# Experts with gate and up weights held by tile, and two products moved ahead of a sum in the scans

### What does this kernel compute?

```python
# experts: 8 of them, one chosen per token, hidden width 512
idx = argmax(x_ @ router.T)
y  = down[idx] @ (silu(gate[idx] @ x_) * (up[idx] @ x_))      # per token
ys = (silu(x_ @ w_gate_s.T) * (x_ @ w_up_s.T)) @ w_down_s.T    # shared
out = y + ys
# state-space layer, 16 states
x_in, res = split(x @ in_proj_w.T + in_proj_b)
xc = silu(causal_conv(x_in, conv_w) + conv_b)
delta, Bp, Cp = split(xc @ x_proj_w.T + x_proj_b)
delta = softplus(delta @ dt_proj_w.T + dt_proj_b)
h[t] = exp(delta[t] * A) * h[t-1] + delta[t] * Bp[t] * xc[t]
y = ((h * Cp).sum(states) + xc * D_param) * silu(res)
out = y @ out_proj_w.T + out_proj_b + (x @ skip_proj_w.T + skip_proj_b)
```

### Which lines change?

The gate and up weights are no longer all in SBUF. The down weights of all eight experts still are; gate and up (1 MB for an expert) are fetched for each tile into one of three buffers, by a DMA whose source is chosen by a register of SyncE. In `gate_up` the weights become the stationary operand, in blocks of 128x128, and the turned tokens the moving one, so that the hidden values come out turned: the four transposes of `turn_hidden` and the ScalarE copy `hidden` go, and VectorE writes the product straight into what `down` reads. The later loads of the last layer's weights stand in the same SyncE loop as the tile loads. In the scans, in chunk 4, the skip product's second half and the turn of the group after next stand ahead of the sum of chunk 3 instead of behind it. The declarations of semaphores, and two semaphores made one, are left out below.

```diff
@@ -35,6 +35,7 @@
 WORK = 9472
 FREE_RAW = 4
 GATHERED_FIRST, IN_FLIGHT = 18, 4
+HELD = 3
 NEG = -1e30
 UP, GATE, DOWN, EW = 0, KT * HID, 2 * KT * HID, 2 * KT * HID + HT * D
 STATES, TAPS, RANK = 16, 4, 64
...
@@ -222,11 +223,12 @@
         tile_expert = sb("tile_expert", [1, ETILES], I32)
         xg_work = pl.take((D,))
         at_map = pl.at
+        down_w = view(arena, 0, (EXPERTS * HT * D,))
+        held_w = [view(arena, EXPERTS * HT * D + n * DOWN, (DOWN,)) for n in range(HELD)]
         xgT = [pl.take((KT, ETILE)) for _ in range(2)]
         e_gate = [pl.take((HID,)) for _ in range(2)]
         logitsT = e_gate[0][:, 0:4 * S]
-        e_h = [pl.take((HID,)) for _ in range(2)]
-        e_hT = pl.take((HT, ETILE))
+        e_hT = [pl.take((HT, ETILE)) for _ in range(2)]
         e_y = [pl.take((D,)) for _ in range(2)]
         w_int = [pl.take((D // 2,), FP).bitcast(BF16) for _ in range(2)]
         slot_token = sb("slot_token", [P, ETILES], I32)
...
@@ -408,7 +409,7 @@
 
             sp.wait_ge(tokback_ps, B // 2)
             for e in range(EXPERTS):
-                sp.dma_start(arena[:, e * EW:(e + 1) * EW], a["ex_w"][e]).then_inc(experts_in, 16)
+                sp.dma_start(down_w[:, e * HT * D:(e + 1) * HT * D], a["ex_w"][e][:, DOWN:EW]).then_inc(experts_in, 16)
             for n in range(B // 4):
                 sp.wait_ge(xn2_ready, 4 * n + 4)
                 theirs = rows_in[4 * n * S:4 * (n + 1) * S].rearrange("(b s) d -> s b d", s=S)
...
@@ -418,6 +419,15 @@
             sp.wait_ge(rows_out, 16 * (B // 2))
             sp.wait_ge(xn2T_ps, B)
             sp.dma_start(raw_gu[:, 0:FREE_RAW, :], a["f_gate"][:, 0:FREE_RAW, :]).then_inc(ffn_in, 16)
+            def load_weights(j):
+                e = sp.value_load(tile_expert[0:1, j:j + 1], min_val=0, max_val=EXPERTS - 1)
+                if j >= HELD:
+                    sp.wait_ge(eup_ps, j - HELD + 1)
+                sp.dma_start(held_w[j % HELD], a["ex_w"][bass.ds(e, 1), :, 0:DOWN].rearrange("o p w -> p (o w)")).then_inc(held_in[j % HELD], 16)
+
+            sp.wait_ge(slots_ready, 2)
+            for j in range(HELD):
+                load_weights(j)
             sp.wait_ge(sdown_ps, 8)
             for dst, name in ((in_w, "in_w"), (in_b, "in_b"), (conv_w, "conv_w"), (conv_b, "conv_b"), (rank_w, "rank_w"),
                               (rank_b, "rank_b"), (bc_w, "bc_w"), (bc_b, "bc_b"), (dt_w, "dt_w"), (dt_b, "dt_b"),
...
@@ -425,10 +435,13 @@
                 sp.dma_start(dst, a[name]).then_inc(ssm_in, 16)
             sp.dma_start(raw_d, a["f_down"]).then_inc(ffn_d_in, 16)
             sp.dma_start(a_neg, a["a_log"].broadcast_to([P, STATES])).then_inc(ssm_in, 16)
-            for w in range(FREE_RAW, 2 * FT):
-                sp.wait_ge(xgT_ps, IN_GUQ + w - FREE_RAW + 1)
-                sp.wait_ge(ffn_in, 16 * (w - FREE_RAW + 1))
-                sp.dma_start(raw_gu[:, w, :], a[("f_gate", "f_up")[w // FT]][:, w % FT, :]).then_inc(ffn_in, 16)
+            for j in range(HELD, ETILES):
+                load_weights(j)
+                w = j - HELD + 1
+                if FREE_RAW <= w < 2 * FT:
+                    sp.wait_ge(xgT_ps, IN_GUQ + w - FREE_RAW + 1)
+                    sp.wait_ge(ffn_in, 16 * (w - FREE_RAW + 1))
+                    sp.dma_start(raw_gu[:, w, :], a[("f_gate", "f_up")[w // FT]][:, w % FT, :]).then_inc(ffn_in, 16)
             sp.wait_ge(wq_ready, 2 * FT)
             for par in range(2):
                 sp.wait_ge(ey_out[par], 16 * (ETILES // 2))
...
@@ -669,10 +682,6 @@
                 act.wait_ge(egate_ps, j + 1)
                 act.activation(e_gate[par], ps[:, 3 - 2 * par, :], ACT.Silu).then_inc(egate_ready, 1)
 
-            def hidden(j):
-                act.wait_ge(ehT_ps, j + 1)
-                act.activation(e_hT, ps[:, 5, :].rearrange("p (m s) -> p m s", m=HT), ACT.Copy).then_inc(ehT_ready, 1)
-
             for j, bank in enumerate(FIRST_TURNS):
                 act.wait_ge(xgT_ps, j + 1)
                 act.activation(xgT[j], ps[:, bank, 0:KT * ETILE].rearrange("p (k s) -> p k s", k=KT), ACT.Copy).then_inc(xgT_ready, 1)
...
@@ -680,7 +689,6 @@
 
             def step(j, par, weights):
                 gate(j + 1, 1 - par)
-                hidden(j)
                 turn(j + 2, par)
                 if weights:
                     act_weights(act, j - 4)
...
@@ -696,8 +704,6 @@
             for j in range(4 + 2 * FT, ETILES - 2):
                 step(j, j % 2, False)
             gate(ETILES - 1, 1)
-            hidden(ETILES - 2)
-            hidden(ETILES - 1)
 
         def act_weights(act, w):
             act.wait_ge(wqT_ps, w + 1)
...
@@ -1124,7 +1130,7 @@
             def hidden(j, par):
                 dve.wait_ge(egate_ready, j + 1)
                 dve.wait_ge(eup_ps, j + 1)
-                dve.tensor_tensor(e_h[par], ps[:, 4 - 2 * par, :], e_gate[par], ALU.mult).then_inc(eh_ready, 1)
+                dve.tensor_tensor(e_hT[par].rearrange("p m s -> p (m s)"), ps[:, 4 - 2 * par, :], e_gate[par], ALU.mult).then_inc(eh_ready, 1)
 
             def answer(j, par):
                 dve.wait_ge(ey_ps, j + 1)
...
@@ -1657,33 +1663,25 @@
                     last = pe.transpose(ps[:, 0, k * ETILE:(k + 1) * ETILE], xg(j)[:, k * P:(k + 1) * P], ident)
                 last.then_inc(xgT_ps, 1)
 
-            def gate_up(j, par, j_before=None):
-
-                e = expert(j)
+            def gate_up(j, par):
+
                 pe.wait_ge(xgT_ready, j + 1)
+                pe.wait_ge(held_in[j % HELD], 16 * (j // HELD) + 16)
                 for bank, at, done in ((3 - 2 * par, GATE, egate_ps), (4 - 2 * par, UP, eup_ps)):
-                    for k in range(KT):
-                        last = pe.matmul(ps[:, bank, :], xgT[par][:, k, :], arena[:, bass.ds(e * EW + at + k * HID, HID)],
-                                         start=k == 0, stop=k == KT - 1)
+                    for m in range(HT):
+                        for k in range(KT):
+                            held = held_w[j % HELD][:, at + k * HID + m * P:at + k * HID + (m + 1) * P]
+                            last = pe.matmul(ps[:, bank, m * ETILE:(m + 1) * ETILE], held, xgT[par][:, k, :], start=k == 0, stop=k == KT - 1,
+                                             skip_group_check=True)
                     last.then_inc(done, 1)
-                    if at == GATE and j_before is not None:
-                        e_before = expert(j_before)
-                        turn_hidden(j_before, 1 - par)
-                return e_before if j_before is not None else None
-
-            def down(j, e):
-                pe.wait_ge(ehT_ready, j + 1)
+
+            def down(j, par, e):
+                pe.wait_ge(eh_ready, j + 1)
                 pe.wait_ge(ey_ready, j + 1)
                 for m in range(HT):
-                    last = pe.matmul(ps[:, 6, 0:D], e_hT[:, m, :], arena[:, bass.ds(e * EW + DOWN + m * D, D)],
+                    last = pe.matmul(ps[:, 6, 0:D], e_hT[par][:, m, :], down_w[:, bass.ds(e * HT * D + m * D, D)],
                                      start=m == 0, stop=m == HT - 1)
                 last.then_inc(ey_ps, 1)
-
-            def turn_hidden(j, par):
-                pe.wait_ge(eh_ready, j + 1)
-                for m in range(HT):
-                    last = pe.transpose(ps[:, 5, m * P:(m + 1) * P], e_h[par][:, m * P:(m + 1) * P], ident)
-                last.then_inc(ehT_ps, 1)
 
             def expert(j):
                 return pe.value_load(tile_expert[0:1, bass.ds(j, 1)], min_val=0, max_val=EXPERTS - 1)
...
@@ -1693,17 +1691,19 @@
             pe.wait_ge(sresid_ready, 8 + 2)
 
             def step(j, par, weights):
-                e_down = gate_up(j + 1, 1 - par, j)
+                e_down = expert(j)
+                gate_up(j + 1, 1 - par)
                 turn(j + 2)
-                down(j, e_down)
+                down(j, par, e_down)
                 if weights:
                     pe_weights(pe, j - 4, par)
 
             for j in range(ETILES - 2):
                 step(j, j % 2, 4 <= j < 4 + 2 * FT)
-            down(ETILES - 2, gate_up(ETILES - 1, 1, ETILES - 2))
-            turn_hidden(ETILES - 1, 1)
-            down(ETILES - 1, expert(ETILES - 1))
+            e_down = expert(ETILES - 2)
+            gate_up(ETILES - 1, 1)
+            down(ETILES - 2, 0, e_down)
+            down(ETILES - 1, 1, expert(ETILES - 1))
 
         def pe_weights(pe, w, par):
...
@@ -1892,19 +1892,21 @@
                         convolve(g + 1)
                     if before and c == AT_OUT:
                         project_out(g - 1)
+                    if c == AT_SKIP[1]:
+                        skip(g, par, 1)
+                    if turn_next and c == AT_TURN:
+                        turn(g + 2)
                     if c > 0:
                         reduce(g, c - 1, par)
                     if more and c == AT_RANK:
                         project_x(g + 1, 1 - par)
                     if more and c == AT_DT:
```

(20 more changed lines are left out.)

### Where does the old version spend its time?

How to read it: one execution, slowest core, us unless ns; L and a number is a source line. 1 busy time by engine, 2 the same in 40 slices (tenths; PEclk the granted TensorE clock), 3 DMA queues, 4 the chain that set the end, 5 groups by cost and what they waited for, 6 DMA issues and landing times. The chain is left out here.

```text
span 767.0 us, 11714 instructions
## 1 busy us (share of the span) xinstructions
PE 689.1 (90%) x3814; PEld 453.1 (59%) x3814; DVE 493.9 (64%) x895; ACT 375.6 (49%) x852; POOL 296.3 (39%) x249
## 2 busy tenths in 40 slices
PE   7789999998999999999996689899899897759986
PEld 5568888886566655666664556557566564324444
DVE  1466666666542215444215779998999899995686
ACT  0366666665311122233222666875876774212964
POOL 0011111110026013111211058888888888430436
PEclk9999999999999999999998899999999999978999
DMA  9990000001213041111004202202201201000003
GB/s 242 359 409 23 0 0 0 0 0 38 88 26 98 0 120 35 49 42 35 21 28 112 98 14 84 99 14 85 97 25 72 98 33 66 0 0 1 1 0 97
DMA packets 17831, 50.04 MB, mean 65 GB/s; under 512 B 3935, under 2 KB 12291, under 8 KB 15619
## 3 DMA queue, kind: packets, MB, share of 16 engines
q1 hardware_dynamic: 15683, 43.79, 16.6%
q0 software_dynamic: 2112, 5.77, 2.7%
HBM read 42.85 MB, written 6.70 MB: 65 GB/s over the span
## 5 line engine op out<-in xcount | busy, mean ns | idle before, releaser
L517 POOL TENSOR_TENSOR arena<-arena 128x904 f32<-128x904 f32 x64 | 125.0, 1953 | 43.6 <-DVE arena L1341 39.5
L1341 DVE TENSOR_TENSOR_SCAN arena<-ps,arena 128x452 f32<-128x452 f32 x128 | 133.6, 1086 | 6.9 <-ACT ps L828 2.1
L828 ACT ACTIVATE ps<-arena,sh_w 128x448 f32<-128x448 f32 x128 | 79.1, 631 | 71.8 <-DVE arena L1341 71.5
L1666 PE MATMUL ps<-arena,work 128*128 x176 | 84.2, 603 | 0.0
L592 ACT ACTIVATE work<-ps,work 113x113 f32<-113x113 f32 x256 | 66.8, 387 | 31.3 <-DVE work L960 31.3
L1331 DVE TENSOR_TENSOR arena<-arena,ps 128x904 f32<-128x904 f32 x64 | 69.2, 1081 | 11.6 <-PE ps L1841 11.3
L563 POOL DMA_INDIRECT answers_e<-work,slot_token x22 | 21.6, 980 | 135.1 <-DVE work L1131 132.3
L456 POOL TENSOR_TENSOR xT<-work 128x452 f32<-128x452 f32 x16 | 15.1, 943 | 141.2 <-DVE work L949 141.2
L1854 PE MATMUL ps<-arena,const 128*128 128x452 f32 x80 | 42.5, 615 | 19.1 <-POOL arena L521 18.7
L1859 PE MATMUL ps<-arena,const 128*128 128x452 f32 x96 | 44.7, 590 | 12.5 <-POOL arena L517 12.5
L1127 DVE TENSOR_TENSOR work<-ps,work 128x512 f32<-128x512 f32 x22 | 15.2, 692 | 55.8 <-PE ps L1666 50.1
(11 more groups left out here) (270 smaller groups left out, 1385.5 us busy)
## 6 DMA issues: line engine op xcount, KB each, us to landing
arena<-c_rows SPq DMA_DIRECT2D x8, 1808.0 KB, 6.4
arena<-in_ex_w SPq DMA_DIRECT2D x8, 1536.0 KB, 21.6
rows_in<-xn SPq DMA_DIRECT2D x4, 448.0 KB
xn<-answers_e SPq DMA_DIRECT2D x4, 448.0 KB
out<-resid SPq DMA_DIRECT2D x8, 224.0 KB
arena<-in_patches SPq DMA_DIRECT2D x3, 576.0 KB, 6.3
sh_w<-in_sh_w SPq DMA_DIRECT2D x1, 1536.0 KB, 12.8
resid<-in_txt SPq DMA_DIRECT2D x1, 1232.0 KB
```

Of the source, the lines that this page charges most:

```text
L517: pool.tensor_tensor(read[kp], state[kp], c_all[par][:, 2 * c:2 * c + 2, :].unsqueeze(2).broadcast_to([P, 2, KT, N]), ALU.mult)\
L828: act.activation(decay_ps(n)[:, :, 1:], delta[par].rearrange("p k (b s) -> p (k b) s", b=GB)[:, :, 1:], ACT.Exp, scale=a_neg[:, 2 * c + n: ...
L1341: dve.tensor_tensor_scan(state[kp][:, n].rearrange("p k s -> p (k s)"), decay_ps(n).rearrange("p q s -> p (q s)"), drive[kp][:, n].rearran ...
L1666: last = pe.matmul(ps[:, bank, :], xgT[par][:, k, :], arena[:, bass.ds(e * EW + at + k * HID, HID)], start=k == 0, stop=k == KT - 1)
```

### How long did it take before?

| what | us |
|---|---|
| median of 3 runs | 766.16 |
| the profiled execution: its own time, its span | 768.96, 767.0 |
| TensorE (matmul) busy | 689.1 (90%) |
| VectorE busy | 493.9 (64%) |
| ScalarE busy | 375.6 (49%) |
| GpSimd busy | 296.3 (39%) |
| expert tiles, 301.60 to 397.60 us: TensorE busy, granted clock | 96.00 of 96.00, 1.00 |
| start of the tiles, 272.30 to 301.60 us: TensorE busy, granted clock | 26.63 of 29.30, 0.94 |
| TensorE's longest wait there (before a down product at 288.73, for ScalarE) | 2.67 |
| scans, 445.00 to 684.00 us: TensorE, VectorE, GpSimd busy | 208.24, 219.45, 188.85 of 239.00 |

### What happened to the run time?

The edit saved 0.75% of the run time.

The kernel after takes 760.58 us (median of 5 runs, 758.08 to 761.04) against 765.33 us of the kernel before (median of 5, 764.68 to 766.89); the ratio is 0.9925, with a 95% interval of 0.9901 to 0.9948. It is faster, by 4.75 us, a third of the 15 us forecast. The profiled execution took 760.95 us, its span is 759.1 us.

The account below looks back on a forecast made before the run. TensorE was taken to bound the expert tiles, and VectorE to wait for TensorE's spread in the scans. 766 less 8 (tiles), 1 (last tile) and 6 (scans) gave 751 us, range 744 to 761.

Parts of the forecast that it names:

- 9 us from the expert tiles: Expert tiles: 21 tiles save about 8 us, and the last tile 1 us more.
- 6 us from the scans: Scans: of 11.3 us that VectorE waits for TensorE's spread product, 6 us go, since GpSimd then limits some chunks.
- the pattern of nine: Scans: one shown wait, chunk 5's spread 1.51 us late, stood for all nine waits, 11.3 us together.
- The tile: the mechanism: Steady expert tile: turns of 0.44 us go, 32 narrow records cost no more; 5.99 us falls to about 5.6.
- the possible loss at the start: Fourth tile: its weight load queues behind 2 MB of scan weights and may cost 2 us.
- The last tile lost its turn and copy: End of the expert tiles: the last tile loses a turn and a copy, 1 us more saved.
- about 7 us from release to use: Expert weight fetches: three buffers leave about 7 us for each 1 MB load, enough at over 400 GB/s.
- the rival in which loads of over 6 us do so: Expert tiles: loads at 163 to 205 GB/s set the pace, scans give little, about 775 us; chance of slower 0.08.
- its gain of some 2 us: Scans, chunk 4: skip and turn fill TensorE's idle 0.86 us, so the spread goes some 2 us earlier.

Follow-up runs that it names:

- the experts' part alone: The kernel after with the old order in chunk 4 of the scans put back; 761.41 us against 766.01 for the kernel before, ratio 0.9923.
- the kernel with the fill: The kernel before with four unread products ahead of the sum in chunk 4, skip and turn staying behind it; 764.39 us against 766.01, ratio 0.997.

### Why was the prediction partly wrong: the tiles gain half of the forecast, the scans much less?

The prediction was 751 us: 9 us from the expert tiles and 6 us from the scans. Measured were 760.58 us against 765.33: the direction was right, the gain a third, and the time lies at the very end of the stated range of 744 to 761 us. The main cause of the gain is the tiles, which take 131.02 us instead of 135.56; with the experts' part alone the kernel took 0.9923 of the time before (0.989 to 0.9956), as much as with the whole change (0.9925). Two steps failed: the saving was counted for the first four tiles, which do not run at TensorE's pace, and one wait of the scans was taken for the pattern of nine.

**The tile: the mechanism was right.** The prediction said that the turns of the hidden values go (0.44 us a tile), that 32 narrow records with a weight load each are no dearer than 8 wide ones, and that a tile falls from 5.99 to about 5.6 us. It fell to 5.69: a pair of load and product takes 0.113 us and not 0.11 (the attention's pairs had given 0.11 to 0.12), so gate and up rose from about 3.5 to 3.63 us. By the Trainium skill, page TensorE: Matmul & The Clock Gate, section LDWEIGHTS (loading the stationary operand), a load of 128 columns takes about 107 ns; an estimate from that figure is 3.4 us for 32 loads in a row. The 32 pairs take 6% more than that, but a load's own record lasts 192 ns here (the median of 704) and overlaps its neighbours, so the figure fits the pace and not the record. Nor is it shown that the loads set the pace: the wide records before came 0.43 us apart for 512 columns, which is 0.108 us for 128 without a load for each. From the fifth tile's gate product to the last tile's, 17 tiles, the time fell from 100.95 to 95.98 us: 5.0 us, where 0.39 us for each had made 6.6.

**The first four tiles: the step that failed in this term.** The sum multiplied the saving by 21 tiles, and had the possible loss at the start in words only. Up to the fifth tile's gate product the kernel after takes 26.68 us, before it took 25.52: 1.2 us lost where 1.6 (four times 0.39) were counted as gained. Other traces agree: 25.39 and 25.48 us with the old tiles, 27.28 with the experts' part alone. TensorE waits 3.59 us and then runs the fourth tile at the low clock, 6.53 us for 3.73. The prediction named the fetch of that tile's weights, queued behind the scan weights. The trace names it too, but with a fourth buffer, which lets that fetch go ahead of the scan weights, the wait was still 3.53 us, now for ScalarE. With ScalarE's Exp of the scan weights, which waits for the last of their loads, put two tiles later as well, it was gone. So the wait is ScalarE's in the main, and it was there before the change, in another place (timelines of ScalarE and TensorE before):

```profile
285.96 0.22 ACT L692 ACTIVATE sh_w<-sh_w 128x16 f32<-128x16 f32 x1 [4.00 <-DMA sh_w<-in_a_log]
...
288.73 2.61 PE L1678 MATMUL ps<-arena,work 128*128 x8 [2.67 <-ACT work L674]
```

A faster tile only reaches the same wait sooner, and that, with the low clock behind it, takes the 1.6 us: with four buffers the first four tiles take 25.56 us, as before the change. The other 1.1 us came with three buffers alone. There the fetch held the fourth tile 0.77 us longer (288.52 for 287.75), and the tile ran longer at the low clock (6.53 us for 5.47); what kept the clock low for longer is not shown. The last tile lost its turn and copy as forecast: 0.73 us from its gate product to the end of the stage, for 1.

**The fetch: right in the outcome, with less to spare than thought.** Once the tiles run, 1 MB for each does not set the pace; the rival in which loads of over 6 us do so did not come. They land 5.3 us after issue (the median). The prediction gave them about 7 us from release to use where the queue is held back by the last layer's weights; measured from issue to use it is 6.2 to 6.4 us there, in the eighth to the fifteenth tile, and one load of 6.2 us made the eleventh tile 0.14 us late. With four buffers these tiles have 11.9 us and none is late. The rival's own figure was loose: at the 205 GB/s that it names, 1 MB takes 5.1 us and not over 6.

**The scans: the step that failed, and the term that was mis-sized most.** The prediction took one group's wait of VectorE for the spread, 1.51 us, as the pattern of nine waits that sum to 11.3 us, and counted 6 us of gain. The list of those waits shows two of that kind, worth 1.27 and 0.87 us of their groups against the usual 28.24. In these two groups the clock was low just then: the granted clock is 0.57 from 518.20 to 521.40 and 0.50 from 604.00 to 607.20, and the sum of two records took 1.55 and 1.88 us, in the other groups 1.02. The prediction read its gain of some 2 us off one of them, where skip and turn took 2.45 us (519.63 to 522.08); at full clock they take 1.26 (490.90 to 492.16). In the three other groups with a turn behind the first y TensorE waited for GpSimd as long (0.85 to 0.87 us), and yet the old order cost nothing: the spread came in time. The kernel before with the new order alone took 763.05 us, 0.9971 of the time before (0.995 to 0.9992), 2.2 us less. Beside the experts' part it added nothing that can be measured, and there the old order's trace had one long group and not two. How many groups meet the low clock differs from trace to trace; what decides it was not found. Of the four traces with the new order two meet it in such a group, and these groups last 28.55 and 28.50 us, not over 29. Four unread products in the place of skip and turn did not keep the clock up in all groups.

**What the prediction did not have.** The opening of the scans took 37.33 us instead of 35.63, because a convolution of 16 records ran at the low clock, 5.00 us for 3.32; with the experts' part alone it was 37.22, in the five other traces, those with four buffers among them, 35.62 to 35.66. Why both traces with three buffers have it was not found. In the profiled execution this eats most of the scans' 2 us. The five times of the kernel after fall in two sets, 758.08 and 758.33 at a granted clock of 0.966, and 760.58 to 761.04 at 0.959 to 0.961. Whether the opening makes the difference is not shown: only an execution of the second set was traced, and with the experts' part alone times from 758.24 to 763.92 stand at 0.959 to 0.961. Against that, 2.39 us of the difference of the two profiled executions came before any tile and are chance: a kernel with the old loads had a first tile at 269.39 us, earlier than either, and the text rows, which had landed before any expert weight was asked for, came 1.7 us apart.

### What carries over to other kernels?

A sum of idle time over nine waits is no term for a forecast until each wait has been looked at: here two had the cause that the change takes away. Count a saving per tile only over the tiles that run at the pace of the engine that is made faster, and price the first ones by the wait that they run into, which a faster engine reaches sooner. Look up the clock of a line before taking it for a pattern. Swapping the operands so that a product comes out turned paid here because the narrow products with their loads cost nearly what the wide ones did for the same columns: 0.44 us of turns went for 0.14 us of pairs that are a little dearer.

### What was not expected of the hardware?

In the kernel with the fill the granted clock was 0.52 from 572.00 to 575.50 while TensorE was busy in all of that stretch, and the last idle time ahead of it that the timeline shows was one of 1.14 us, six microseconds earlier (564.81 to 565.95). The same convolution took 3.32 or 5.00 us by the clock alone.
